# A four-stage network on one core: an attention step of two heads by 512 queries in place of four heads by 256

## The chip, the cores and the metric

The kernel runs on one core of a Trainium2 chip. Five engines work beside each other, each through its own list of instructions in order: TensorE (PE; its weight loads are listed as PEld), VectorE (DVE), ScalarE (ACT), GpSimd (POOL) and SyncE (SP, which here only issues DMAs). They meet through semaphores. The metric is the device time of one execution in microseconds; less is better.

## The reference

The program is four residual stages on `x` of 8 batches x 512 tokens x 256 channels, each followed by a layer norm: attention with 16 heads of 16 channels and a linear distance bias (ALiBi), a LoRA mixture, linear attention, and a mixture of experts. The change touches the first stage only:

```
qkv = (x @ Wqkv + bqkv).reshape(B, L, 3, n_heads, head_dim)
q, k, v = qkv[:, :, 0], qkv[:, :, 1], qkv[:, :, 2]
scores = jnp.einsum('bqhd,bkhd->bhqk', q, k) / math.sqrt(head_dim)
bias = -jnp.abs(pos[None, :] - pos[:, None])
scores = scores + slopes[None, :, None, None] * bias[None, None]
probs = jax.nn.softmax(scores, axis=-1)
out = jnp.einsum('bhqk,bkhd->bqhd', probs, v).reshape(B, L, D)
x = _layernorm(x + out @ Wout + bout)
```

with B = 8, L = 512, D = 256, n_heads = 16, head_dim = 16.

## The kernel before

Attention runs batch by batch; one batch is a `row` of 32 units. A row has four quads (q = 0 to 3) of four heads each, and a quad has eight units (u = 0 to 7). Batch 0 and batch 7 are written out, batches 1 to 6 are a loop on every engine. In the text (q, u) is unit u of quad q.

One unit is one score tile of 128 keys by 1024 (head, query) columns. Here `kt = u // 2` is the tile of 128 keys and `f = u % 2` the half of 256 queries; all four heads of the quad take part. The four heads stand in two groups of partitions, e = 0 at partitions 0 to 63 and e = 1 at 64 to 127 (`side(e)`), and in each group two heads one behind the other (jj = 0, 1). So a score product has 64 rows and uses one half of TensorE's array, e = 0 the lower and e = 1 the upper. The steps around it are:

- **Scores** (`scores`, L447 to L474): four products of 256 columns into two PSUM banks of `ps_sc`; `ps_sc` has four banks, two for each of two units in flight. In quad 0, whose biases are steep, the block near the diagonal gets a correction by further products with a selection matrix (`pick_half`): four of 256 columns (`near_hi`, L466) and four of 128 (`near_lo`, L471), in the one half f that holds the diagonal block, so in the units u = 0, 2, 5 and 7.
- **Row maxima** (`maxima`, L476): two products of 512 columns per unit (48 rows, one for each half of the array) into a ring of three banks (`ps_ring`), of the quad that comes two later; DVE reduces each to a column (L625). Their transpose (`mt`, L429) goes back through a DMA as a row of the score operand (`mneg` into `qs`, L243).
- **Exponential**: ACT takes both banks, 1024 columns, into `probs[:, kt, f, :]` (L581) and raises `exp_done`.
- **Bend** (`bend`, L369): in the quads 1 to 3 POOL multiplies the 128 x 4 x 128 block at the diagonal of key tile kt by a table, after the exponential of the unit that holds it.
- **Output** (`pv`, L432): for each kt four products over the columns of `probs`, behind the units u = 4 and 6 (kt = 0, 1) and u = 0 and 2 of the quad after (kt = 2, 3).

Between the units stand the jobs of the batch that follows, at places given by `JOBS`: four projections `qk`, two halves of `v`, four `mt`. ACT copies a finished `qk` to `q32`; POOL splits it into a high and a low part (`split`, L345), at places given by `SPLITS`:

```
SPLITS = {(1, 1): (1,), (2, 0): (2,), (2, 2): (3,)}
...
for kt in range(KT):
    bend(b, q, kt)
    if not last:
        for w in SPLITS.get((q, kt), []):
            split(b + 1, w, False)
```

So split 1 of the next batch stands behind the bend of q = 1, kt = 1 in POOL's list. SP waits for its high part (`max_stack_loads`, L223, `hi_done`) and then issues four DMAs that set up `qm` and `km` for the maxima of the next batch; PE needs them at the first product of unit (2, 0) (`mstack_in`, L479). The other operands (`stack_loads`) are twelve DMAs per pair of quads. SP's list is in order, too.

Of the kernel before, what the change touches and what calls it, by code (L numbers as in the profile page):

```python
# [24 lines left out]
ALU = mybir.AluOpType  # L25
AX = mybir.AxisListType

B, L, D = 8, 512, 256
H, HD = 16, 16
P = 128  # L30
# [5 lines left out]
VW = 32  # L36
# [24 lines left out]
def attention_phase(nc, ctx, block_ctx, a, ident, arena, io, o_dram, rec_dram, slots_dram, zero_done):  # L61
# [150 lines left out]
    def side(e):  # L212

        return 64 * e
# [120 lines left out]
    def _(pool):  # L335
# [33 lines left out]
        def bend(b, q, kt):  # L369

            f = kt // 2
            pool.wait_ge(exp_done, 2 * KT * (NQ * b + q) + 2 * kt + f + 1)
            cut = slice(P * (kt % 2), P * (kt % 2) + P)
            block = probs[:, kt, f, :].rearrange("p (j c) -> p j c", j=QUAD)[:, :, cut]
            pool.tensor_tensor(block, block, near_exp[:, q - 1, kt // 2, :, :], ALU.mult).then_inc(bent, 1)  # L375
# [33 lines left out]
    def _(pe):  # L409
# [22 lines left out]
        def pv(t, q, kt, first):  # L432
# [9 lines left out]
            for j in range(QUAD):  # L442
                m = pe.matmul(ps_o[VW * j:VW * j + VW, :].rearrange("p (f c) -> p f c", f=2), v[:, kt, QUAD * q + j, :],  # L443
                              probs[:, kt, :, HALF * j:HALF * j + HALF], start=kt == 0, stop=kt == KT - 1)
            m.then_inc(pv_done, 1)

        def scores(b, q, u, first):  # L447

            kt, f = u // 2, u % 2
# [5 lines left out]
            bank = [ps_sc[:, 2 * f + e, :].rearrange("p (j c) -> p j c", j=2) for e in range(2)]  # L455
            on_diagonal = q == 0 and f == kt // 2
            for jj in range(2):
                for e in range(2):
                    m = pe.matmul(bank[e][:, jj, :], ks[side(e):side(e) + 64, 2 * q + jj, P * kt:P * kt + P],  # L459
                                  qs[side(e):side(e) + 64, 2 * q + jj, HALF * f:HALF * f + HALF],  # L460
                                  start=jj == 0, stop=not on_diagonal, skip_group_check=True)
            if on_diagonal:
                cols = slice(P * (kt % 2), P * (kt % 2) + P)
                for half in range(2):
                    for e in range(2):
                        pe.matmul(bank[e][:, :, cols], pick_half[side(e):side(e) + 64, half, :],  # L466
                                  near_hi[side(e):side(e) + 64, kt // 2, half, :, :],
                                  start=False, stop=False, skip_group_check=True)
                for half in range(2):
                    for e in range(2):  # L470
# [1520 lines left out]
```

## Time and profile before

| | us |
|---|---|
| three runs, median | 1329.5 |
| three runs, lowest and highest | 1326.96 and 1335.85 |
| profiled execution | 1334.0 |
| its span, first to last instruction | 1332.4 |

The profile is one execution with every instruction's start and length. Starts are in microseconds from the first instruction; a product's length holds its way through the array, so products that lie one behind the other overlap in the list, and what PE really does is read from the distance of their starts. A row in the text's view of order in time ends in a bracket with the idle time before it and what ended that. The granted clock of TensorE is given as a share of 2.4 GHz: 1.00 is 2.4 GHz, 0.50 is 1.2 GHz. Attention lies at about 60 to 500 us; a batch of the loop takes some 54.7 us.

### The profile page before, as it was taken

To read this page: it belongs to the slowest core of one execution; us is meant where nothing else is said; L and a number is where in the kernel's file an instruction comes from. 1 tells how busy PE (TensorE), PEld (TensorE's weight loads), DVE (VectorE), ACT (ScalarE), POOL (GpSimd) and SP (SyncE) were. 2 spreads that over 40 slices of the span, in tenths; PEclk is the share of its full clock that TensorE was granted. 3 is DMA by queue.
4 is the path that set the end of the run, shared out by engine and by line. 5 is a ranking of instruction groups with operands and counts; after the bars stand their busy time and mean duration, and the time that the engine had idled before them with its cause. 6 is when DMAs were issued, how large, how long until landed. Compare 5 with 4: busy or idle time off the path is not lost. (4 is left out here: it accounts for less than half of the span.)

```text
span 1332.4 us, 23560 instructions
## 1 busy us (share of the span) xinstructions
PE 1169.6 (88%) x6708; PEld 796.8 (60%) x6709; DVE 768.6 (58%) x1839; ACT 570.3 (43%) x882; POOL 439.8 (33%) x382
## 2 busy tenths in 40 slices
PE   4599999999999985799999986983999999999885
PEld 3255555555555534687788875552666666666553
DVE  4577787787877833588788873621322222222587
ACT  3066676666767771232233220320333333333353
POOL 4044544445444344422233110578000000000675
PEclk8599999999999996899999996896999999999897
DMA  7935967869678563333221110672112222222454
GB/s 148 119 65 120 149 122 137 154 130 145 124 128 162 117 178 121 121 95 96 93 89 54 48 50 16 223 242 94 48 63 63 65 65 64 66 64 66 121 175 139
DMA packets 90283, 144.63 MB, mean 109 GB/s; under 512 B 13744, under 2 KB 53808, under 8 KB 89792
## 3 DMA queue, kind: packets, MB, share of 16 engines
q1 hardware_dynamic: 78880, 107.32, 37.4%
q0 software_dynamic: 11360, 36.78, 8.8%
q8 instruction: 22, 0.36, 0.1%
q14 instruction: 21, 0.17, 0.0%
HBM read 65.94 MB, written 44.30 MB: 83 GB/s over the span
## 5 line engine op out<-in xcount | busy, mean ns | idle before, releaser
L625 DVE TENSOR_REDUCE mx<-ps_ring 128x1 f32<-128x512 f32 x512 | 325.2, 684 | 93.6 <-PE ps_ring L481 89.4
L581 ACT ACTIVATE probs<-ps_sc 128x1024 f32<-128x1024 f32 x256 | 255.2, 1025 | 153.7 <-PE ps_sc L459 92.0
L481 PE MATMUL ps_ring<-km,qm 48*128 48x512 f32 x512 | 204.3, 479 | 26.7 <-DMA km<-qkhi 18.5
L1665 PE MATMUL ps_up<-expert_w,xT 128*128 (+1 forms) x416 | 202.0, 609 | 12.4 <-ACT xT L1721 12.4
L1681 PE MATMUL ps_y<-expert_w,hT 128*128 (+1 forms) x832 | 202.1, 387 | 3.2 <-ACT hT L1733 3.2
L459 PE MATMUL ps_sc<-qs,ks 64*128 64x256 f32 x1024 | 169.1, 306 | 16.9 <-DMA qs<-mneg 14.9
L481 PEld LDWEIGHTS ps_ring<-km,qm 48*128 48x128 f32 x512 | 98.3, 194 | 140.0 <-DVE mx L625 78.0
L375 POOL TENSOR_TENSOR probs<-probs,near_exp 128x512 f32<-128x512 f32 x96 | 122.8, 1282 | 148.6 <-ACT probs L581 148.6
L1646 POOL DMA_INDIRECT io<-routed_scratch,slot x64 | 62.6, 978 | 326.3 <-DMA routed_scratch<-yrow 306.3
L1681 PEld LDWEIGHTS ps_y<-expert_w,hT 128*128 128x128 f32 x832 | 153.3, 194 | 21.4 <-ACT hT L1733 3.7
L1817 DVE TENSOR_TENSOR pre<-ps_up,arena 128x512 f32<-128x512 f32 x104 | 71.8, 691 | 149.1 <-PE ps_up L1665 146.6
L443 PE MATMUL ps_o<-probs,v 128*32 128x512 f32 x1024 | 137.8, 610 | 1.6 <-POOL probs L375 1.5
L1733 ACT COPY hT<-ps_h 128x512 f32<-128x512 f32 x104 | 61.0, 586 | 176.9 <-PE ps_h L1673 176.9
L459 PEld LDWEIGHTS ps_sc<-qs,ks 64*128 64x128 f32 x1024 | 117.4, 189 | 28.1 <-DMA qs<-mneg 14.9
L1665 PEld LDWEIGHTS ps_up<-expert_w,xT 128*128 128x128 f32 x416 | 72.6, 195 | 66.0 <-issue 51.3
L1721 ACT COPY xT<-ps_x 128x256 f32<-128x256 f32 x104 | 38.7, 372 | 114.2 <-PE ps_x L1657 113.5
L1824 DVE TENSOR_TENSOR yrow<-ps_y,b 128x256 f32<-128x256 f32 x72 | 30.6, 424 | 87.9 <-PE ps_y L1681 87.9
L1657 PEld LDWEIGHTS ps_x<-ident,xrow 128*128 128x128 f32 x208 | 29.9, 145 | 83.3 <-issue 55.3
L1633 POOL DMA_INDIRECT slots_scratch<-x_all,slot x64 | 62.1, 970 | 30.4 <-issue 18.9
L1727 ACT ACTIVATE hid<-pre 128x512 f32<-128x512 f32 x104 | 65.7, 632 | 5.9 <-DVE pre L1817 5.9
L1673 PE MATMUL ps_h<-ident,hid 128*128 128x128 f32 x416 | 63.1, 275 | 1.9 <-ACT hid L1727 1.9
L1657 PE MATMUL ps_x<-ident,xrow 128*128 128x128 f32 x208 | 41.1, 280 | 26.2 <-DMA xrow<-slots_scratch 22.1
(216 smaller groups left out, 1648.5 us busy)
## 6 DMA issues: line engine op xcount, KB each, us to landing
slots_scratch<-zeros POOLq DMA_DIRECT2D x8, 1152.0 KB, 5.6
xrow<-slots_scratch SPq DMA_DIRECT2D x72, 128.0 KB, 2.0
routed_scratch<-yrow SPq DMA_DIRECT2D x72, 128.0 KB, 1.7
qs<-qkhi SPq DMA_DIRECT2D x64, 128.0 KB, 5.8
ks<-qkhi SPq DMA_DIRECT2D x64, 128.0 KB, 6.2
o_scratch<-oT SPq DMA_DIRECT2D x32, 256.0 KB, 3.2
expert_w<-in_rw_dram POOLq DMA_DIRECT2D x16, 512.0 KB, 4.9
xS<-in_xT_dram SPq DMA_DIRECT2D x8, 512.0 KB, 3.3
```

The lines of the kernel that those rows point to most:

```text
L375: pool.tensor_tensor(block, block, near_exp[:, q - 1, kt // 2, :, :], ALU.mult).then_inc(bent, 1)
L443: m = pe.matmul(ps_o[VW * j:VW * j + VW, :].rearrange("p (f c) -> p f c", f=2), v[:, kt, QUAD * q + j, :], probs[:, kt, :, HALF * j:HALF * ...
L459: m = pe.matmul(bank[e][:, jj, :], ks[side(e):side(e) + 64, 2 * q + jj, P * kt:P * kt + P], qs[side(e):side(e) + 64, 2 * q + jj, HALF * f: ...
L481: pe.matmul(ps_ring[:, bank, :], qm[side(e):side(e) + SUB + HD, 2 * q + jj, P * qt:P * qt + P], km[side(e):side(e) + SUB + HD, 2 * q + jj, ...
L581: act.activation(probs[:, kt, f, :], ps_sc[:, 2 * f:2 * f + 2, :].rearrange("p a b -> p (a b)"), ACT.Exp).then_inc(exp_done, 1)
L625: dve.tensor_reduce(mx[:, q % 2, c:c + 1], ps_ring[:, bank, :], AX.X, ALU.max, negate=True).then_inc(mx_done, 1)
L1657: m = pe.transpose(ps_x[:, P * k:P * k + P], xrow[:, par, P * k:P * k + P], ident[:, :])
L1665: m = pe.matmul(ps_up[:, par, :], xT[:, k, :], w1[:, e, k, :], start=k == 0, stop=k == KC - 1)
L1673: m = pe.transpose(ps_h[:, par, P * c:P * c + P], hid[:, P * c:P * c + P], ident[:, :])
L1681: m = pe.matmul(ps_y[:, par, 0:D], hT[:, c, :], w2[:, e, c, :], start=c == 0, stop=c == FC - 1)
L1727: act.activation(hid[:, :], pre[:, :], ACT.Gelu).then_inc(gelu_done, 1)
L1817: dve.tensor_tensor(pre[:, :].rearrange("p (o f) -> p o f", o=1), ps_up[:, par:par + 1, :], b1[:, e, :], ALU.add).then_inc(up_free, 1)
```

## The change

A unit is now one key tile, one jj (two heads, one in each half of the array) and all 512 queries. Its scores are two products of 512 columns, the one of the upper half (e = 1) written first, so that in the list the halves alternate: maximum e = 0, score e = 1, score e = 0, maximum e = 1. `probs[:, kt, jj, :]` holds two heads by 512 queries, and `pv` reads 512 columns in one piece. The diagonal block of a key tile now lies in both units of that tile. So in quad 0 all eight units have corrections, each of 128 columns: four products for jj = 0 (`near_hi`) and eight for jj = 1 (`near_hi` and `near_lo`). And `bend` waits for the second unit of its key tile in all cases: for kt = 0 and 1 it waited for the first before (f = kt // 2 = 0), for kt = 2 and 3 for the second already. Its block has the form 128 x 2 x 2 x 128 and as many elements as before.

```diff
@@ -368,11 +368,10 @@
 
         def bend(b, q, kt):
 
-            f = kt // 2
-            pool.wait_ge(exp_done, 2 * KT * (NQ * b + q) + 2 * kt + f + 1)
-            cut = slice(P * (kt % 2), P * (kt % 2) + P)
-            block = probs[:, kt, f, :].rearrange("p (j c) -> p j c", j=QUAD)[:, :, cut]
-            pool.tensor_tensor(block, block, near_exp[:, q - 1, kt // 2, :, :], ALU.mult).then_inc(bent, 1)
+            pool.wait_ge(exp_done, 2 * KT * (NQ * b + q) + 2 * kt + 2)
+            block = probs[:, kt, :, :].rearrange("p j (e c) -> p e j c", e=2)[:, :, :, P * kt:P * kt + P]
+            factor = near_exp[:, q - 1, kt // 2, :, :].rearrange("p (e j) c -> p e j c", e=2)
+            pool.tensor_tensor(block, block, factor, ALU.mult).then_inc(bent, 1)
 
         x_low(0)
         for w in range(2):
@@ -440,37 +439,35 @@
                 if not first:
                     pe.wait_ge(o_copied, t)
             for j in range(QUAD):
-                m = pe.matmul(ps_o[VW * j:VW * j + VW, :].rearrange("p (f c) -> p f c", f=2), v[:, kt, QUAD * q + j, :],
-                              probs[:, kt, :, HALF * j:HALF * j + HALF], start=kt == 0, stop=kt == KT - 1)
+                e, jj = j // 2, j % 2
+                m = pe.matmul(ps_o[VW * j:VW * j + VW, :], v[:, kt, QUAD * q + j, :],
+                              probs[:, kt, jj, L * e:L * e + L], start=kt == 0, stop=kt == KT - 1)
             m.then_inc(pv_done, 1)
 
         def scores(b, q, u, first):
 
-            kt, f = u // 2, u % 2
+            kt, jj = u // 2, u % 2
             if u == 0:
                 pe.wait_ge(mrow_in[q], 16 * b + 16)
                 pe.wait_ge(stack_in[q // 2], 192 * b + 192)
             if not (first and q == 0 and u < 2):
                 pe.wait_ge(exp_done, unit(b, q, u) - 1)
-            bank = [ps_sc[:, 2 * f + e, :].rearrange("p (j c) -> p j c", j=2) for e in range(2)]
-            on_diagonal = q == 0 and f == kt // 2
-            for jj in range(2):
-                for e in range(2):
-                    m = pe.matmul(bank[e][:, jj, :], ks[side(e):side(e) + 64, 2 * q + jj, P * kt:P * kt + P],
-                                  qs[side(e):side(e) + 64, 2 * q + jj, HALF * f:HALF * f + HALF],
-                                  start=jj == 0, stop=not on_diagonal, skip_group_check=True)
-            if on_diagonal:
-                cols = slice(P * (kt % 2), P * (kt % 2) + P)
+            bank = [ps_sc[:, 2 * jj + e, :] for e in range(2)]
+            near = q == 0
+            for e in (1, 0):
+                m = pe.matmul(bank[e], ks[side(e):side(e) + 64, 2 * q + jj, P * kt:P * kt + P],
+                              qs[side(e):side(e) + 64, 2 * q + jj, :], start=True, stop=not near, skip_group_check=True)
+            if near:
+                cols = slice(P * kt, P * kt + P)
                 for half in range(2):
                     for e in range(2):
-                        pe.matmul(bank[e][:, :, cols], pick_half[side(e):side(e) + 64, half, :],
-                                  near_hi[side(e):side(e) + 64, kt // 2, half, :, :],
-                                  start=False, stop=False, skip_group_check=True)
-                for half in range(2):
-                    for e in range(2):
-                        m = pe.matmul(bank[e][:, 1, cols], pick_half[side(e):side(e) + 64, half, :],
-                                      near_lo[side(e):side(e) + 64, kt // 2, half, :],
-                                      start=False, stop=half == 1, skip_group_check=True)
+                        m = pe.matmul(bank[e][:, cols], pick_half[side(e):side(e) + 64, half, :],
+                                      near_hi[side(e):side(e) + 64, kt // 2, half, jj, :],
+                                      start=False, stop=half == 1 and jj == 0, skip_group_check=True)
+                        if jj == 1:
+                            m = pe.matmul(bank[e][:, cols], pick_half[side(e):side(e) + 64, half, :],
+                                          near_lo[side(e):side(e) + 64, kt // 2, half, :],
+                                          start=False, stop=half == 1, skip_group_check=True)
             m.then_inc(scores_done, 1)
 
         def maxima(b, q, i, e, bank):
@@ -572,13 +569,13 @@
         def row(b, first, last):
             for q in range(NQ):
                 for u in range(UNITS):
-                    kt, f = u // 2, u % 2
+                    kt, jj = u // 2, u % 2
                     if u == 3 and not (first and q == 0):
                         o_copy(NQ * b + q - 1, first and q == 1)
                     act.wait_ge(scores_done, unit(b, q, u) + 1)
-                    if f == 0 and not (first and q == 0):
+                    if jj == 0 and not (first and q == 0):
                         act.wait_ge(pv_done, KT * (NQ * b + q - 1) + kt + 1)
-                    act.activation(probs[:, kt, f, :], ps_sc[:, 2 * f:2 * f + 2, :].rearrange("p a b -> p (a b)"),
+                    act.activation(probs[:, kt, jj, :], ps_sc[:, 2 * jj:2 * jj + 2, :].rearrange("p a b -> p (a b)"),
                                    ACT.Exp).then_inc(exp_done, 1)
                     if (q, u) == X_SPLIT and not last:
                         x_high(b + 1)
```

On PE, quad 0, units 0 and 1 of the last batch (`waits` names the semaphores that a row waits for; `ps_ring<-km,qm` is a maximum, `ps_sc<-qs,ks` a score, `ps_o<-probs,v` an output product). Before:

```order
L481 MATMUL ps_ring<-km,qm 128x512 [waits mstack_in1,mx_done]
L459 MATMUL ps_sc<-qs,ks 128x256 [waits exp_done,stack_in0,mrow_in0]
L459 MATMUL ps_sc<-qs,ks 128x256 x3
L466 MATMUL ps_sc<-near_hi,pick_half 128x2x128 x4
L471 MATMUL ps_sc<-near_lo,pick_half 128x128 x4
L481 MATMUL ps_ring<-km,qm 128x512 [waits mx_done]
L443 MATMUL ps_o<-probs,v 32x512 [waits bent,exp_done]
L443 MATMUL ps_o<-probs,v 32x512 x3
L481 MATMUL ps_ring<-km,qm 128x512 [waits mx_done]
L459 MATMUL ps_sc<-qs,ks 128x256 [waits exp_done]
L459 MATMUL ps_sc<-qs,ks 128x256 x3
```

The same place in the changed kernel (its lines are numbered one to three less):

```order
L478 MATMUL ps_ring<-km,qm 128x512 [waits mstack_in1,mx_done]
L458 MATMUL ps_sc<-qs,ks 128x512 [waits exp_done,stack_in0,mrow_in0]
L458 MATMUL ps_sc<-qs,ks 128x512
L464 MATMUL ps_sc<-near_hi,pick_half 128x128 x4
L478 MATMUL ps_ring<-km,qm 128x512 [waits mx_done]
L443 MATMUL ps_o<-probs,v 32x512 [waits bent,exp_done]
L443 MATMUL ps_o<-probs,v 32x512 x3
L478 MATMUL ps_ring<-km,qm 128x512 [waits mx_done]
L458 MATMUL ps_sc<-qs,ks 128x512 [waits exp_done]
L458 MATMUL ps_sc<-qs,ks 128x512
L464 MATMUL ps_sc<-near_hi,pick_half 128x128
L468 MATMUL ps_sc<-near_lo,pick_half 128x128
```

The last two rows stand four times over in unit 1. Unit 0 lost its four `near_lo` products and unit 1, which had none, has eight near products; in each unit four scores became two.

On POOL, quad 1 of batch 0 (`qkhi` and `qklo` are the two parts of a split, `probs<-probs,near_exp` is a bend). Before:

```order
L353 CAST qkhi<-q 128x512 [waits stack_in0,qk_free,mstack_in0]
L355 TENSOR_TENSOR qklo<-q,qkhi 128x512 [waits hi_done]
L375 TENSOR_TENSOR probs<-probs,near_exp 128x4x128 [waits exp_done] x2
L353 CAST qkhi<-q 128x512 [waits stack_in0,qk_free,mstack_in0]
L355 TENSOR_TENSOR qklo<-q,qkhi 128x512 [waits hi_done]
```

And in the changed kernel:

```order
L353 CAST qkhi<-q 128x512 [waits stack_in0,qk_free,mstack_in0]
L355 TENSOR_TENSOR qklo<-q,qkhi 128x512 [waits hi_done]
L374 TENSOR_TENSOR probs<-probs,near_exp 128x2x2x128 [waits exp_done] x2
L353 CAST qkhi<-q 128x512 [waits stack_in0,qk_free,mstack_in0]
L355 TENSOR_TENSOR qklo<-q,qkhi 128x512 [waits hi_done]
```

Nothing changed places on POOL. What moved is the value of `exp_done` for which the two bends wait: by the code above, from the first to the second unit of their key tile.

## Rows read from the trace of the kernel before

**Rows 1.** The page's costliest group: busy us, mean ns, idle before and its releaser.

```profile
L625 DVE TENSOR_REDUCE mx<-ps_ring 128x1 f32<-128x512 f32 x512 | 325.2, 684 | 93.6 <-PE ps_ring L481 89.4
```

**Rows 2.** PE in order of time, units (1, 0) and (1, 1) of batch 4.

```profile
301.29 0.50 PE L481 MATMUL ps_ring<-km,qm 48*128 48x512 f32 x1
301.29 0.61 PE L459 MATMUL ps_sc<-qs,ks 64*128 64x256 f32 x3
...
301.96 1.06 PE L443 MATMUL ps_o<-probs,v 128*32 128x512 f32 x8
302.95 0.50 PE L481 MATMUL ps_ring<-km,qm 48*128 48x512 f32 x1
...
303.97 0.39 PE L417 MATMUL ps_ring<-xhi,wqk_lo 128*128 128x512 f32 x1
304.20 0.40 PE L416 MATMUL ps_ring<-xhi,wqk_hi 128*128 128x512 f32 x1
```

**Rows 3.** PE in order of time, unit (0, 7) of batch 4, which has near products.

```profile
298.57 0.50 PE L481 MATMUL ps_ring<-km,qm 48*128 48x512 f32 x1
...
298.92 0.28 PE L466 MATMUL ps_sc<-near_hi,pick_half 64*128 64x256 f32 x1
...
299.04 0.39 PE L466 MATMUL ps_sc<-near_hi,pick_half 64*128 64x256 f32 x2
299.16 0.33 PE L471 MATMUL ps_sc<-near_lo,pick_half 64*128 64x128 f32 x2
...
299.70 0.50 PE L416 MATMUL ps_ring<-xhi,wqk_hi 128*128 128x512 f32 x1
```

**Rows 4.** PE in order of time, start of (1, 3) and of (1, 5).

```profile
307.09 0.50 PE L481 MATMUL ps_ring<-km,qm 48*128 48x512 f32 x1
...
309.80 0.50 PE L481 MATMUL ps_ring<-km,qm 48*128 48x512 f32 x1
```

**Rows 5.** PE in order of time, first product of (2, 0).

```profile
315.94 0.49 PE L481 MATMUL ps_ring<-km,qm 48*128 48x512 f32 x1 [1.07 <-DMA km<-qkhi]
```

**Rows 6.** SP's issues of `qm` and `km`, first and last of four.

```profile
309.04 0.55 SPq L221 DMA_DIRECT2D qm<-qkhi  x1
...
310.92 0.60 SPq L221 DMA_DIRECT2D km<-qkhi  x1
```

**Rows 7.** POOL in order of time, bend of (1, kt 1) and high part of split 1.

```profile
307.18 1.28 POOL L375 TENSOR_TENSOR probs<-probs,near_exp 128x512 f32<-128x512 f32 x1 [1.48 <-ACT probs L581]
308.40 0.61 POOL L353 CAST qkhi<-q 128x512 fp32r<-128x512 f32 x1
```

**Rows 8.** ACT in order of time: copy of `qk` 1, exponentials of (1, 2) and (1, 3).

```profile
305.33 0.69 ACT L544 ACTIVATE q<-ps_ring,bqs 128x512 f32<-128x512 f32 x1 [0.57 <-PE ps_ring L420]
306.08 1.02 ACT L581 ACTIVATE probs<-ps_sc 128x1024 f32<-128x1024 f32 x1
...
307.88 1.94 ACT L581 ACTIVATE probs<-ps_sc 128x1024 f32<-128x1024 f32 x2 [0.19 <-PE ps_sc L459]
```

**Rows 9.** Tile `km`, 85 to 94 us (batch 0).

```profile
DMA to landing us min/median/max: 4.0/4.4/4.9
```

**Rows 10.** Tile `km`, 308 to 317 us (batch 4).

```profile
DMA to landing us min/median/max: 4.1/4.6/5.0
```

**Rows 11.** Stretches: length; busy of PE, PEld, DVE, ACT, POOL; granted clock; DMA; GB/s.

```profile
106.40:108.80 2.40, 0.18 (x1) 0.00 (x0) 1.64 (x3) 1.02 (x1) 1.77 (x2) 1.00 0.94 195
...
110.60:113.90 3.30, 3.30 (x20) 1.85 (x20) 2.48 (x4) 1.94 (x2) 1.28 (x2) 0.50 0.10 11
...
316.00:319.00 3.00, 3.00 (x22) 1.70 (x23) 1.97 (x4) 1.46 (x2) 2.38 (x2) 1.00 1.01 236
```

**Rows 12.** PE in order of time around that wait of batch 0, from (3, 0).

```profile
108.82 0.51 PE L459 MATMUL ps_sc<-qs,ks 64*128 64x256 f32 x4 [2.25 <-DMA qs<-mneg]
...
110.49 0.78 PE L481 MATMUL ps_ring<-km,qm 48*128 48x512 f32 x1
...
114.33 0.28 PE L429 MATMUL ps_ring<-ident,mx 128*16 128x128 f32 x1
```

## The prediction

> **What bounds the kernel now.** I read the page first: of its groups the reduction of the maxima on DVE is the costliest, 512 x 684 ns [rows 1], and attention lies in the first 500 of 1332 us; nothing behind it changes. Then I read one batch of the loop, batch 4 (289 to 344 us), in order of time on PE, and at each product asked whether it starts because the product before it is through or because another engine let it go. Three patterns come out.
>
> First, PE is nearly always the one that is late. A unit starts at 301.29, its output products at 301.96, the next unit at 302.95 [rows 2]: 0.67 us for two maxima and four scores, 0.99 for an output step, with nothing but changes of the array's mode between them. The three scores listed with the maximum at 301.29 start beside it, in the other half of the array, at once [rows 2].
>
> Second, where two units stand without a projection between them, DVE is late: from the start of (1, 3) to that of (1, 5) there are 2.71 us [rows 4]. PE's own work there is one unit and an output step, 1.66, and one unit that follows without change of mode, whose two products of 512 columns per half take 0.23 each (304.20 - 303.97 [rows 2]), 0.46: together 2.12. DVE's four reductions take 4 x 0.684 = 2.74 [rows 1]. So such a pair hides some 0.59 us of PE time.
>
> Third, one wait is for a DMA. The first maximum of (2, 0) starts at 315.94 after 1.07 us of idle PE, released by `km<-qkhi` [rows 5]. Followed back: the last of four issues is at 310.92, the first at 309.04 [rows 6]; the longest of the two `km` loads lands 5.0 us after its issue [rows 10], 310.92 + 5.0 = 315.9. The first issue stands at the end of the cast of split 1, 308.40 + 0.61 = 309.01 [rows 7]. The cast starts where the bend before it ends (307.18 + 1.28 = 308.46), though what it reads, ACT's copy, has been ready since 305.33 + 0.69 = 306.02 [rows 8]. And the bend starts when the exponential of (1, 2) ends, 306.08 + 1.02 = 307.10 [rows 7, 8]. So this chain, exponential, bend, cast, DMA, sets the start of (2, 0) in every batch that loads a successor: seven of eight.
>
> **The change part by part.** *Bend waits for the second unit.* The bend of (1, kt 1) now waits for the exponential of (1, 3). That starts at 307.88 where (1, 2) starts at 306.08 [rows 8]: 1.80 us later. Bend, cast and issues follow at the same distance, since POOL and SP have nothing else there (POOL was idle for 1.48 us before this bend [rows 7]). Does the landing move as far? In batch 0, with no other loads ahead in the queue, `km` lands 4.0 to 4.9 us after its issue [rows 9], in batch 4 behind twelve stack loads after 4.1 to 5.0 [rows 10]: at most 0.1 of the time is the queue's, and that the later issue would save. So PE waits 1.7 us longer, 1.07 becomes 2.8, and 7 x 1.7 = +11.9 us. Its cover is used up already, as the present wait shows. Bounds: 0, if the landing were the queue's alone, and 7 x 1.8 = 12.6. The bends of kt = 0 and of the other quads start later too, but the output step that reads them stands three units behind, and the two later splits wait for ACT or for a bend of kt = 2, whose wait is unchanged: nothing. The bend's new form has as many elements; the trace has no such form, the cast and subtraction next to it cost by elements, so 1.28 again. `mneg` for quad 2, the stores and the stack loads stand behind the four issues on SP and slip by 1.8, as PE does: nothing.
>
> *Corrections in all units of quad 0.* Unit (0, 7), with four `near_hi` and four `near_lo`, takes from 298.57 to 299.70 = 1.13 [rows 3], a unit without them 0.67 [rows 2]: 0.46 for four products in each half, 0.115 each. And 256 columns or 128 makes no difference: starts of `near_hi` lie at 298.92 and 299.04, the `near_lo` follow at 299.16 [rows 3]. So the price goes by products: two per half in a unit of jj = 0 (0.23), four in one of jj = 1 (0.46). Before: 0.46 in the units 0, 2, 5, 7. The differences from u = 0 to 7 are -0.23, +0.46, -0.23, +0.46, +0.23, 0, +0.23, 0, a sum of +0.92 per batch. Units 0 to 2 cancel; 3 and 4 (+0.69) are a pair that waits for DVE and hides 0.59; unit 6 has no such cover. That leaves 0.10 + 0.23 = 0.33, x 8 = +2.6 us. Bounds: 0, if DVE hides all, and 8 x 0.92 = 7.4.
>
> *Two scores instead of four, halves in alternation, output in one piece.* A half of the array has 1024 columns per unit before and after. One product of 512 columns takes 0.23 [rows 2], two of 256 take 2 x 0.12 (distance of the `near_hi` [rows 3]): at most 0.01 per unit, 256 x 0.01 = 2.6, of which the waits for DVE and DMA swallow half or more. I take -1.0; bounds -2.6 and 0. The output step reads as many columns; ACT's instruction is the same.
>
> *The clock.* In batch 0 PE waits 2.25 us for another DMA, until 108.82 [rows 12]; the granted clock is 1.00 in that wait and 0.50 from 110.60 to 113.90 [rows 11], that is 1.2 in place of 2.4 GHz. After the wait of 1.07, which ended at 315.94 [rows 5], it stays at 1.00, from 316 to 319 [rows 11]. The new wait of 2.8 is longer than the one that was followed by the fall, so I expect the fall in most batches. Its price: from (3, 1) to the transpose behind the output step takes 114.33 - 110.49 = 3.84 us at 1.2 GHz [rows 12], a pair of units with output step at 2.4 GHz 2.71 [rows 4]: 1.13. Part of the slow stretch may lie in the wait itself, so I take 1.0 in six of seven batches: +6.0; bounds 0 and 7 x 1.13 = 7.9. The Trainium skill ("TensorE: Matmul & The Clock Gate", section "Loop structure matters more than you think") warns of just this, matmul bursts with a long DMA wait between them. By its rule alone the result would be the +6.0 taken here, and without it the sum is that of the first rival; the trace agrees for the wait of 2.25 us.
>
> **The sum.** On the profiled execution's 1334.0: +11.9 + 2.6 - 1.0 + 6.0 = +19.5, 1353.5. That execution stands 4.5 above the median of the runs, 1329.5. The change is in the same loop for every run, so I put it on the median: 1349.
>
> **The rivals.** *The clock stays.* The wait grows, but PE's clock doesn't fall, as after the wait of 1.07 us [rows 5, 11]: +13.5, 1343. For it: the time of the fall behind 2.25 us may have hung on more than the wait. Against it: 2.8 is longer.
>
> *Not slower: the queue, not the issue, sets the landing.* If the twelve loads ahead held the four loads back, a later issue would land as early as now, the wait stays 1.07 and only corrections and scores are left: +2.6 - 1.0 = +1.6, 1331. It decides as soon as the queue's part of the 5.0 us is 1.8 or more. For it: the twelve stack loads stand ahead of the four on SP's list, and DMA is busy there (share 1.01 from 316 to 319 [rows 11]). Against it: the same loads without anything ahead of them take within 0.1 as long [rows 9, 10].
>
> *Faster: products run in the order of the list.* If PE kept that order, before's unit would run maximum, score, score beside score, score beside score, maximum, with only the middle ones in pairs: 0.23 + 0.12 + 0.12 + 0.23 = 0.70, after the change 0.46, a gain of 0.24 in each unit that doesn't wait for DVE. With half of 256, -31 us, against +19.5: 1318. Against it: a whole unit with its first weight load and its change of mode takes 0.67, less than these streams alone, and a score starts beside the first maximum [rows 2]; the alternation is there already. The Trainium skill (same page, "The mechanism" in the part on row and column tiling) says that matmuls start and end in the list's order; the trace differs, since the list's first score shares the half of the maximum at 301.29, and yet scores start beside that maximum.
>
> **How the numbers follow.** The wait with the clock's fall, 1349: 0.60. The clock stays, 1343: 0.22. The landing stays, 1331: 0.11. Faster: 0.04. Dearer than forecast (corrections at 7.4, a bend form that costs more on POOL, 0.1 us of which makes 0.7 in seven batches): 0.03. The likeliest one's own range comes from its bounds: low 11.9 + 0 - 2.6 + 3 = +12, high 12.6 + 7.4 + 7.9 = +28, 1342 to 1357. For 8 in 10 the low end goes into the gap towards 1331: 1337 to 1358. A measurement of this kernel can tell about 1% from no change, 13.3 us, 1342.8. The first case and the dear one are slower by more, the second lies on the line and I give it half (0.11): 0.74 slower; 0.22 within; 0.04 faster.
>
> **What would show it.** In the profile after: the bend of (1, kt 1) starts behind the exponential of (1, 3), and the cast of split 1 about 1.8 us later against (1, 2)'s exponential; the first maximum of (2, 0) idles 2.7 to 2.9 us for `km`, in seven batches; the granted clock falls to 0.50 shortly after it; a batch of the loop takes 57.5 to 58 us instead of 54.7; a regular unit stays at 0.65 to 0.67, unit (0, 6) takes 0.2 more, and 48 near products stand in each batch. The prediction is wrong if `km` lands no later against PE, if the units before an output step get shorter by 0.1 or more, or if DVE hides the corrections of unit 6 as well and the clock doesn't fall.

## The result, and the profile after

The changed kernel takes 1355.4 us (median of 4 runs, 1354.27 to 1357.38) beside 1331.7 for the kernel before (4 runs): 1.0187 times as long, 95% interval [1.0155, 1.0219]. It is slower by 1.9%. The profiled execution took 1356.07, 22.1 more than that of before.

The chain of [rows 5 to 8] now looks so, again in batch 4. POOL in order of time, the bend of (1, kt 1) and the cast of split 1:

```profile
321.31 1.28 POOL L374 TENSOR_TENSOR probs<-probs,near_exp 128x512 f32<-128x512 f32 x1 [2.84 <-ACT probs L578]
322.53 0.62 POOL L353 CAST qkhi<-q 128x512 fp32r<-128x512 f32 x1
```

ACT, the exponentials of (1, 2) and of (1, 3) with the one after it:

```profile
318.41 1.02 ACT L578 ACTIVATE probs<-ps_sc 128x1024 f32<-128x1024 f32 x1
...
320.21 1.94 ACT L578 ACTIVATE probs<-ps_sc 128x1024 f32<-128x1024 f32 x2 [0.17 <-PE ps_sc L458]
```

SP, the first and the last of the four issues:

```profile
323.17 0.55 SPq L221 DMA_DIRECT2D qm<-qkhi  x1
...
325.05 0.60 SPq L221 DMA_DIRECT2D km<-qkhi  x1
```

Tile `km`, 320 to 331 us, answering to [rows 10]:

```profile
DMA to landing us min/median/max: 4.0/4.4/4.9
```

PE in order of time: unit (0, 7), a regular unit, and the start of (2, 0) up to (2, 1), answering to [rows 3], [rows 2] and [rows 5]:

```profile
310.84 0.50 PE L478 MATMUL ps_ring<-km,qm 48*128 48x512 f32 x1
...
311.69 0.45 PE L478 MATMUL ps_ring<-km,qm 48*128 48x512 f32 x1
...
312.07 0.50 PE L415 MATMUL ps_ring<-xhi,wqk_hi 128*128 128x512 f32 x1
...
315.31 0.50 PE L478 MATMUL ps_ring<-km,qm 48*128 48x512 f32 x1
...
315.98 0.51 PE L415 MATMUL ps_ring<-xhi,wqk_hi 128*128 128x512 f32 x1
...
329.96 0.50 PE L478 MATMUL ps_ring<-km,qm 48*128 48x512 f32 x1 [2.78 <-DMA km<-qkhi]
...
331.13 1.94 PE L443 MATMUL ps_o<-probs,v 128*32 128x512 f32 x8
332.99 0.79 PE L478 MATMUL ps_ring<-km,qm 48*128 48x512 f32 x1
```

And three stretches around that wait, with the columns of [rows 11]:

```profile
327.00:329.90 2.90, 0.18 (x2) 0.00 (x0) 1.27 (x2) 1.02 (x1) 1.26 (x1) 1.00 1.05 177
330.40:333.80 3.40, 3.40 (x16) 0.79 (x13) 1.38 (x2) 1.02 (x1) 0.00 (x0) 0.50 1.07 221
333.80:337.00 3.20, 3.20 (x20) 1.50 (x18) 2.17 (x4) 2.29 (x3) 1.71 (x2) 1.00 1.09 131
```

The reader is to follow one distance through these rows. From the start of the exponential (1, 2) the bend starts 2.90 us later (321.31 - 318.41), where it was 1.10 [rows 7, 8]; the cast 4.12 instead of 2.32; the first issue 4.76 instead of 2.96 [rows 6]. Each is 1.80 later, and the last load lands 4.9 after its issue: 325.05 + 4.9 = 329.95, where PE starts. The bend's new form takes 1.28, as the old one did. The wait of 1.07 has become 2.78, and behind it the granted clock is 0.50: the output step takes 332.99 - 331.13 = 1.86 instead of 0.99.

The table gives the distance from the first exponential of a quad to that of the next, of the traces; batch 7 is taken to the start of its last exponential.

| | batch 0 | batches 1 to 6, sum | batch 2, by quads | batch 7 |
|---|---|---|---|---|
| before | 58.99 | 329.72 | 12.98, 14.67, 13.45, 13.65 | 40.55 |
| after | 62.11 | 351.14 | 13.68, 16.30, 14.97, 13.41 | 41.37 |

Attention before its first exponential is 1.5 shorter and what lies behind batch 7 is 1.8 shorter, so the ledger is -1.5 + 3.1 + 21.4 + 0.8 - 1.8 = +22.0. The two shorter parts run the same code in both kernels, and they vary as much among the fourteen traces of this document: the first exponential starts at 63.7 to 65.5, and what lies behind the last one takes 828.6 to 836.8. So the -3.3 is no doing of the change; inside attention the two traces differ by 25.3. In the loop quad 1 brings the longer wait (+1.6), quad 2 the slow clock (+1.5), quads 0 and 3 together the corrections (+0.70 - 0.24, the last because unit (0, 0) of the next batch has two products per half fewer).

### The profile page after: what moved, and what is told of

It is laid out like the page before. It is cut to its first block and busy times, and to the rows that moved or that the text cites. A ratio compares the mean times of both kernels' runs of the same rounds, so it can differ in the third digit from the quotient of the medians.

```text
span 1354.2 us, 22792 instructions
## 1 busy us (share of the span) xinstructions
PE 1180.6 (87%) x6324; PEld 763.7 (56%) x6325; DVE 772.4 (57%) x1839; ACT 569.6 (42%) x882; POOL 438.6 (32%) x382
## 5 line engine op out<-in xcount | busy, mean ns | idle before, releaser
L478 PE MATMUL ps_ring<-km,qm 48*128 48x512 f32 x512 | 207.1, 487 | 39.3 <-DMA km<-qkhi 31.6
L478 PEld LDWEIGHTS ps_ring<-km,qm 48*128 48x128 f32 x512 | 89.4, 198 | 173.3 <-DVE mx L622 85.2
L458 PE MATMUL ps_sc<-qs,ks 64*128 64x512 f32 x512 | 170.8, 452 | 13.0 <-DMA qs<-mneg 11.9
L1678 PEld LDWEIGHTS ps_y<-expert_w,hT 128*128 128x128 f32 x832 | 153.6, 195 | 21.4 <-ACT hT L1730 3.7
L443 PE MATMUL ps_o<-probs,v 128*32 128x512 f32 x1024 | 142.1, 628 | 1.7 <-POOL probs L374 1.5
L1662 PEld LDWEIGHTS ps_up<-expert_w,xT 128*128 128x128 f32 x416 | 72.5, 195 | 65.5 <-issue 51.1
L458 PEld LDWEIGHTS ps_sc<-qs,ks 64*128 64x128 f32 x512 | 75.1, 192 | 22.0 <-DMA qs<-mneg 12.4
```

The costliest lines, as they stand in the source:

```text
L443: m = pe.matmul(ps_o[VW * j:VW * j + VW, :], v[:, kt, QUAD * q + j, :], probs[:, kt, jj, L * e:L * e + L], start=kt == 0, stop=kt == KT - 1)
L458: m = pe.matmul(bank[e], ks[side(e):side(e) + 64, 2 * q + jj, P * kt:P * kt + P], qs[side(e):side(e) + 64, 2 * q + jj, :], start=True, sto ...
L478: pe.matmul(ps_ring[:, bank, :], qm[side(e):side(e) + SUB + HD, 2 * q + jj, P * qt:P * qt + P], km[side(e):side(e) + SUB + HD, 2 * q + jj, ...
L1662: m = pe.matmul(ps_up[:, par, :], xT[:, k, :], w1[:, e, k, :], start=k == 0, stop=k == KC - 1)
L1678: m = pe.matmul(ps_y[:, par, 0:D], hT[:, c, :], w2[:, e, c, :], start=c == 0, stop=c == FC - 1)
```

## The experiments

Every run stands beside runs of the kernel before on its chip, whose medians are 1331.6 (runs 1 to 4), 1332.4 (5 to 8) and 1331.8 (9 to 12).

**1. The later bend alone, in the kernel before.**

```diff
-            pool.wait_ge(exp_done, 2 * KT * (NQ * b + q) + 2 * kt + f + 1)
+            pool.wait_ge(exp_done, 2 * KT * (NQ * b + q) + 2 * kt + 2)
```

> The kernel before with one edit: the bends wait for the second unit of their key tile, as in the changed kernel; scores, corrections and output as before. Theory (the bend's wait delays split 1, its loads and PE, and the longer wait lets the clock fall): the first maximum of (2, 0) idles 2.7 to 2.8 us in place of 1.07, seven falls of the clock, +11.9 for the waits and +7 to +10 for the clock, 1351 to 1354 against 1331.7. Rival A (the score products and corrections make the changed kernel slow, the wait is incidental): within 4 us of before. Rival B (the wait grows but the clock's fall costs nothing): +11.9, 1343.6.

Measured 1346.2, 1.0123 [1.0092, 1.0153]. PE in order of time, the first maximum of (2, 0) in batch 4:

```profile
325.94 0.50 PE L481 MATMUL ps_ring<-km,qm 48*128 48x512 f32 x1 [2.77 <-DMA km<-qkhi]
```

The wait is that of the changed kernel, the clock is at 0.50 for a stretch behind it in all seven batches, and a loop batch takes 57.94 (quads 12.98, 16.34, 14.97, 13.65). So the one line makes 3.2 of the 3.6 us per batch. The total is 5 below the expectation. In part that is because batch 0 grows by only 0.4 and the batches 3 and 5 by 2.4: there the kernel before waits for `mneg` at (3, 0) (2.25 [rows 12], and about 0.7 in each of the other two, as their third quads of 14.16 and 14.22 show; for batch 5 the profile names an exponential as what ended the wait, but in run 9, where `mneg` is moved, that quad too takes 13.45), and those waits go when PE comes later. Attention as a whole grows by 18.2 in this trace; what lies behind it, the same code, takes 4.7 less than in the trace of before. The total alone is nearer to rival B, 1343.6, than to the theory. What speaks against that rival is the trace: the third quads, in which the slow stretches lie, take 14.97 in place of 13.45.

**2. The changed kernel, with split 1 one bend earlier.**

```diff
-SPLITS = {(1, 1): (1,), (2, 0): (2,), (2, 2): (3,)}
+SPLITS = {(1, 0): (1,), (2, 0): (2,), (2, 2): (3,)}
```

> The changed kernel with split 1 of POOL moved ahead of the bend of (1, kt 1) (behind the bend of kt 0). Theory: km lands before PE needs it, the wait of 2.77 goes to nothing in seven batches (-19) and the falls of the clock behind it with it (-8 to -10): 1326 to 1329, so not slower than before. Rival A (scores and corrections): it stays at 1345 or more.

Measured 1350.7, 1.014 [1.0104, 1.0176]: the expectation missed by 22. The wait for `km` did shrink, and its slow clock went, but a new wait of 1.6 to 2.3 came in six of seven batches, at the first score of (3, 0), in five of them with a slow clock behind it. PE in order of time, batch 4:

```profile
341.54 0.79 PE L458 MATMUL ps_sc<-qs,ks 64*128 64x512 f32 x2 [2.24 <-DMA qs<-mneg]
```

**3. The changed kernel, with PE busy during the wait.** Ten products that nothing reads stand ahead of the first maximum of (2, 0); `warm` is an argument of `maxima` that is set in quad 2.

```diff
             if i == 0 and e == 0:
+                if warm:
+                    for _ in range(10):
+                        pe.matmul(ps_ring[:, bank, :], whi[:, 0, 0, :], xhi[:, 0, :], start=True, stop=True)
                 pe.wait_ge(mstack_in[q // 2], 64 * b + 64)
```

> The changed kernel with ten products of 512 columns, whose result is overwritten, on PE ahead of the first maximum of (2, 0), so that PE is busy for some 2.4 us of the wait; the loads land when they did. It adds work and leaves nothing out. Theory (idle PE lets the clock fall, and the fall costs 1.0 to 1.4 in each of seven batches): no clock of 0.50 behind that wait, 1345 to 1348. Rival (the slow stretch costs nothing, since DVE and the loads set the pace there): falls gone, time at 1355 within 2.

Measured 1350.5, 1.0134 [1.0103, 1.0165], 2.5 above the expectation. The granted clock stays at 1.00 through the batches 1 to 6, and the batches 1 to 4 take 56.8 instead of 58.3: 1.5 us is what one slow stretch costs. PE in order of time, from the ten products of batch 4 to the step behind them (the output step takes 333.13 - 332.13 = 1.00), and the stretch of the batches 1 to 6 with the columns of [rows 11]:

```profile
328.44 2.57 PE L478 MATMUL ps_ring<-xhi,wqk_hi 128*128 128x512 f32 x10
331.29 0.50 PE L481 MATMUL ps_ring<-km,qm 48*128 48x512 f32 x1 [0.28 <-DMA km<-qkhi]
...
332.13 1.06 PE L443 MATMUL ps_o<-probs,v 128*32 128x512 f32 x8
333.13 0.50 PE L481 MATMUL ps_ring<-km,qm 48*128 48x512 f32 x1
```

```profile
131.70:473.30 341.60, 333.58 (x2245) 165.33 (x2244) 261.74 (x427) 226.85 (x252) 157.71 (x139) 1.00 0.74 132
```

Batch 0 lost 5.6 again (67.70 beside 62.11), 2.0 in its first quad and 3.6 in its fourth, behind a wait for `mneg` of 2.65 us. The stretch after that, with the columns of [rows 11]:

```profile
113.00:123.20 10.20, 9.40 (x35) 3.69 (x36) 4.54 (x8) 4.22 (x5) 1.59 (x2) 0.50 0.23 32
```

**4. The kernel before, with split 1 one bend earlier** (the edit of run 2).

> The kernel before with split 1 moved ahead of the bend of (1, kt 1). Theory: the wait of 1.07 for km goes as well, 7 x 1.07 to 7 x 1.24 = -7.5 to -8.7: 1323 to 1324. Rival (another wait, for mneg of quad 2 or a score operand, takes its place at once): 1331.

Measured 1342.9, 1.0084 [1.0059, 1.011]: slower where faster was expected. Tile `km`, 309 to 321 us:

```profile
DMA to landing us min/median/max: 6.3/6.7/7.2
```

PE in order of time around (3, 0), and then two stretches:

```profile
333.34 0.39 PE L481 MATMUL ps_ring<-km,qm 48*128 48x512 f32 x1
335.66 0.79 PE L459 MATMUL ps_sc<-qs,ks 64*128 64x256 f32 x4 [1.93 <-DMA qs<-mneg]
```

```profile
333.50:335.60 2.10, 0.23 (x2) 0.00 (x0) 1.69 (x3) 1.02 (x1) 1.51 (x2) 1.00 0.94 212
335.70:342.40 6.70, 6.70 (x33) 2.84 (x33) 3.18 (x5) 2.98 (x3) 1.90 (x3) 0.50 0.43 44
```

`km` was issued 2.2 us earlier and took 7.2 instead of 5.0 to land [rows 10]. Counted from the batch's first exponential the last of the four lands at 26.73; in the kernel before at 26.72. So in the kernel before two limits fall on one point: the issue, and the twelve stack loads ahead in the queue, which land until 22.3, with the four behind them about 1.1 apart (311.48 less the batch's start of 289.17, and 315.89 for the last). The new wait has the same root on the other side: `mneg` for quad 3 is issued behind the twelve stack loads of the next batch, and these now land 1.05 apart instead of 0.95 (batch 4; in the kernel before 0.80 to 1.02 in the batches 2 to 6, and 1.01 or more just in those two, 3 and 5, that wait for `mneg`). Why they do is not settled; runs 8 to 12 take `mneg` out of their way instead.

**5. The kernel before, with 48 near products.** Each `near_hi` of 256 columns becomes two of 128.

```diff
-                        pe.matmul(bank[e][:, :, cols], pick_half[side(e):side(e) + 64, half, :],
-                                  near_hi[side(e):side(e) + 64, kt // 2, half, :, :],
-                                  start=False, stop=False, skip_group_check=True)
+                        for jj in range(2):
+                            pe.matmul(bank[e][:, jj, cols], pick_half[side(e):side(e) + 64, half, :],
+                                      near_hi[side(e):side(e) + 64, kt // 2, half, jj, :],
+                                      start=False, stop=False, skip_group_check=True)
```

> The kernel before with each of its four near_hi products per diagonal unit written as two of 128 columns, so 48 near products per batch in place of 32, in the same four units and with the same columns. Theory (the price goes by products, 0.115 us each per half of the array): +0.23 us in each of the units (0,0), (0,2), (0,5), (0,7), one of which DVE may hide, so +0.7 to +0.9 per batch and a time of 1336 to 1339 beside 1331.6 for before. Rival (the price goes by columns): the two halves cost what the one did, 1331 to 1333.

Measured 1341.9, 1.0065 [1.0036, 1.0093] (7 runs, 1336.24 to 1347.66). In quad 0 of a loop batch the trace shows +0.77 and in quad 3 +0.24 for unit (0, 0) of the next batch, 1.0 in all; the theory's 4 x 0.23 is 0.92, so DVE hides nothing here. The price goes by products: the columns are the same. The total is 3 above the expectation, by the third quads of the loop (13.7 to 14.2 beside 13.45 in five of the six) and by batch 0 (63.14 beside 58.99), most of it in its first quad (17.77 beside 13.95). That quad lies for the most part under a clock of 0.50, and it is long wherever there are 48 near products: 15.4 to 18.2 in the nine traces with 48, 13.7 to 14.0 in the five with 32.

**6. The changed kernel, with the corrections in turn.**

```diff
-                        if jj == 1:
+                    if jj == 1:
+                        for e in range(2):
                             m = pe.matmul(bank[e][:, cols], pick_half[side(e):side(e) + 64, half, :],
```

> The changed kernel with the corrections of a jj = 1 unit listed hi e0, hi e1, lo e0, lo e1 in place of hi e0, lo e0, hi e1, lo e1, so that the halves of the array take turns in the list. Theory (the list's pairs on one half hold the other half back by one product, 0.1 us, in each jj = 1 unit): unit (0,7) takes 1.13 instead of 1.23, a loop batch is 0.2 to 0.4 shorter than 58.35, and the time is 1352 to 1354 beside 1355.4 for after. Rival (the order within the corrections means nothing): 1355 to 1356, unit (0,7) stays at 1.23.

Measured 1348.9, 1.0145 [1.0103, 1.0188] (1345.37 to 1357.96), 3 below the expectation. PE in order of time, unit (0, 7) of batch 4:

```profile
308.68 0.50 PE L479 MATMUL ps_ring<-km,qm 48*128 48x512 f32 x1
...
309.43 0.44 PE L479 MATMUL ps_ring<-km,qm 48*128 48x512 f32 x1
...
309.80 0.50 PE L415 MATMUL ps_ring<-xhi,wqk_hi 128*128 128x512 f32 x1
```

The unit takes 1.12 (309.80 - 308.68) where the changed kernel took 1.23; its second maximum starts after 0.75 instead of 0.85. A loop batch takes 57.88, 0.45 less, which is all that the corrections had cost: quad 0 takes 13.23, 0.25 more than before, and quad 3 0.24 less. In the traced execution the clock, too, does not fall in the batches 4 and 6, although PE waits 2.78 and 2.77 for `km` in them; their third quads take 1.3 and 1.5 less for it (13.64 and 13.45 beside 14.95 in batch 3). That was the fastest of the four runs; whether the clock spared the others as well, no trace shows.

**7. The changed kernel, with its scores in the other order.**

```diff
-            for e in (1, 0):
+            for e in (0, 1):
                 m = pe.matmul(bank[e], ks[side(e):side(e) + 64, 2 * q + jj, P * kt:P * kt + P],
```

> The changed kernel with the scores listed e = 0, e = 1 in place of e = 1, e = 0: maximum e0, score e0, score e1, maximum e1, so that the halves no longer alternate in the list. Theory (the halves run beside each other whatever the list says, so the alternation gave nothing): 1354 to 1357, a loop batch of 58.3 and a regular unit of 0.65 to 0.67 as in the changed kernel. Rival (a product waits until the one ahead of it in the list has its half): 0.23 more in every unit that does not wait for DVE, some 128 of 256, so about 1380 or more, a regular unit of 0.88 to 0.90.

Measured 1356.5, 1.0189 [1.0164, 1.0214], as the changed kernel. PE in order of time, a regular unit:

```profile
316.54 0.50 PE L478 MATMUL ps_ring<-km,qm 48*128 48x512 f32 x1
316.55 0.73 PE L458 MATMUL ps_sc<-qs,ks 64*128 64x512 f32 x2
316.88 0.40 PE L478 MATMUL ps_ring<-km,qm 48*128 48x512 f32 x1
317.21 0.50 PE L415 MATMUL ps_ring<-xhi,wqk_hi 128*128 128x512 f32 x1
```

It takes 0.67 (317.21 - 316.54), as in the changed kernel (315.98 - 315.31) and before [rows 2]: the alternation in the list gives nothing. The Trainium skill ("TensorE: Matmul & The Clock Gate", "The mechanism") says that matmuls start and end in the list's order. By it the score of the upper half could not start ahead of the one listed before it, which shares the half of the maximum, and this unit would be longer by one stream of 512 columns; the trace differs.

**8. The changed kernel, split 1 early and `mneg` between the halves of the stack loads.** `stack_loads` gets an argument that names the halves e it issues; to the edit of run 2 comes:

```diff
-                stack_loads(b + 1, 0, False)
+                stack_loads(b + 1, 0, False, (0,))
             mrow_load(3, NQ * b + 3)
+            if not last:
+                stack_loads(b + 1, 0, False, (1,))
```

> The changed kernel with split 1 one bend earlier (as in the second run) and, on SP, the load of mneg for quad 3 between the two halves of the twelve stack loads instead of behind them. Theory (the second run lost its gain because mneg stood behind twelve loads that the queue spaced by 1.06 us, and PE's waits for it were followed by a slow clock): the wait for mneg at (3,0) is gone, no fall of the clock behind it, a loop batch of 54.8 to 55.2 and a time of 1328 to 1332. Rival (mneg lands late for another reason, or the wait moves to another load): a wait of over 1 us stays at (3,0) or appears at (0,0), and the time stays over 1343.

Measured 1328.9, 0.9961 [0.9942, 0.998]. PE in order of time, the starts of (2, 0) and (3, 0) in batch 4:

```profile
314.89 0.50 PE L480 MATMUL ps_ring<-km,qm 48*128 48x512 f32 x1 [0.75 <-DMA km<-qkhi]
...
328.04 0.39 PE L480 MATMUL ps_ring<-km,qm 48*128 48x512 f32 x1
328.04 0.62 PE L460 MATMUL ps_sc<-qs,ks 64*128 64x512 f32 x2
```

The wait at (3, 0) is gone and 0.75 is left at (2, 0); the clock does not fall in the loop, and a loop batch takes 54.85. So these two moves take back all of the change's loss, and run 2 missed because of `mneg`. What they are worth without the change is the next run's question.

**9. The same two edits in the kernel before.**

> The kernel before with both edits of the eighth run (split 1 one bend earlier, mneg for quad 3 between the halves of the stack loads). Control for what the change itself is worth once no wait grows. Theory: km still lands at 26.7 us after the batch's first exponential, so its wait of 1.07 stays; the waits for mneg (batches 0, 3 and 5 of before) go; a loop batch of 54.7 everywhere, 1324 to 1329, that is 0 to 5 below the eighth run's 1328.9 (the corrections). Rival (the new form of the step has a gain of its own in the units): slower than the eighth run, 1331 or more.

Measured 1324.3, 0.9952 [0.993, 0.9975], 4.6 below run 8. So the kernel before gains by the same two moves, 7.5 beside its own runs. A loop batch takes 54.74 beside 54.85; PE still waits 1.1 at (2, 0). Most of the difference is batch 0's first quad, 13.70 beside 18.17, the quad that run 5 showed to be dear with 48 near products: there the clock, at 0.50 from about 24 us on, rises at 71.2 us here and at 78.8 in run 8.

**10. The changed kernel, with only the queue cleared.** The split stays where the change left it; to the second edit of run 8 comes:

```diff
             if not first:
+                stack_loads(b, 1, False, (0,))
                 o_store(NQ * b - 1)
             mrow_load(1, NQ * b + 1)
             if not first:
-                stack_loads(b, 1, False)
+                stack_loads(b, 1, False, (1,))
```

> The changed kernel with its split where the change left it, but with the first six of the stack loads of quads 2 and 3 issued at the batch's start, ahead of the output's store and of mneg for quad 1, and mneg for quad 3 between the halves of the other stack loads; so the queue is empty ahead of the four qm/km loads. Theory (at this place the issue sets the landing, not the queue): km lands as late as in the changed kernel, 6.7 after the first of the four issues, PE waits 2.7 to 2.8 for it, the clock falls behind it, and the time is 1352 to 1357. Rival (the queue holds km back here too): a wait of 1.3 or less, 1340 or less.

Measured 1354.7, 1.0198 [1.0153, 1.0243], as the changed kernel. PE in order of time, then tile `km` from 320 to 331 us:

```profile
329.96 0.55 PE L481 MATMUL ps_ring<-km,qm 48*128 48x512 f32 x1 [2.80 <-DMA km<-qkhi]
```

```profile
DMA to landing us min/median/max: 4.0/4.4/4.9
```

With the queue empty ahead of them the four loads land no sooner after their issue. In the changed kernel the wait is the issue's alone.

**11 and 12. Both moves, and `mneg`'s:** the edits of runs 2, 8 and 10 together, in the changed kernel (with the corrections in turn) and in the kernel before.

> The changed kernel with all of it: split 1 one bend earlier, the stack loads of quads 2 and 3 begun at the batch's start, mneg for quad 3 between the halves of the other stack loads, corrections in turn. Theory (issue and queue each set the landing of km, so moving both takes the wait away): no idle PE of over 0.4 at (2,0), no fall of the clock in the loop, a loop batch of 53.5 to 54.0, 1318 to 1323. Rival (a third limit holds km, or the loads at the batch's start make mneg for quad 1 late): the batch stays at 54.4 or more, 1325 or more.

> The kernel before with the same three moves of splits and loads. Theory: its wait of 1.07 for km goes in seven batches and the waits for mneg in batches 0, 3 and 5; a loop batch of 53.6 to 53.9, 1317 to 1322, so the change and the kernel before differ by at most 3 once nothing waits for a DMA. Rival as in the eleventh run: 1325 or more.

Measured 1320.4, 0.9933 [0.9898, 0.9968], and 1316.8, 0.9905 [0.987, 0.994]. Run 12 in order of time on PE, the start of (2, 0) in batch 4, and tile `km` from 298 to 309 us:

```profile
306.88 0.39 PE L484 MATMUL ps_ring<-km,qm 48*128 48x512 f32 x1
...
307.12 0.47 PE L484 MATMUL ps_ring<-km,qm 48*128 48x512 f32 x1
```

```profile
DMA to landing us min/median/max: 4.0/4.4/4.8
```

The first maximum of (2, 0) follows the last of (1, 7) after 0.24, with no wait. The issue is 2.2 earlier as in run 4, and now the landing is too. Loop batches take 53.72 and 53.77 (quad 1 13.63 and 13.67). Without waits for DMAs the two forms of the step cost the same in the loop; what is left between the runs is 3.5 where at most 3 was expected. Inside attention the two traces differ by 3.8, and batch 0's first quad (17.90 beside 13.98, again with 48 and with 32 near products) makes all of it. Run 12 is faster than both kernels.

## Why the prediction came out as it did

It said 1349 for 1355.4, slower by the wait and the clock behind it. Its steps, one by one:

- **The wait for `km`, +11.9: right.** The seven waits add up to 19.5 beside 7.45 before, +12.05. Run 1 shows the one line that makes them, runs 8 and 11 that they go when split and loads move, and run 10 that the later landing is the issue's. So the rival that the queue sets the landing is refuted for a later issue. The step behind it, that at most 0.1 of the 5.0 is the queue's, holds only in that direction: run 4 shows that an earlier issue gains nothing, since the queue's limit lies at the same point.
- **The clock, +6.0: right in kind, mis-sized.** The prediction took 1.0 in six of seven batches. The clock fell in all seven. In the loop a fall costs about 1.5 (run 3), and 3.0 in batch 5, where the stretch at 0.50 was longer. The third quads of the loop grew by 8.3 in sum and the second ones by 0.4 more than their waits, 8.7 in all; it would be 1.5 more, had the slow clock not covered the two waits for `mneg` of the batches 3 and 5. In batch 0 the slow clock put about 2 us into the third quad, but there it took the place of the wait of 2.25 [rows 12], which is gone (15.58 beside 15.55). The price of 1.13 worked out from rows had been taken down to 1.0 because part of the slow stretch might lie in the wait; in the loop it lies behind it (0.50 from 330.4, the wait ends at 329.96). The rival that the clock stays falls with this.
- **Corrections, +2.6: mis-sized.** The batches 1 to 7 show +3.4, a loop batch 0.46 instead of 0.33. That the price goes by products is shown by run 5. What the step left out is the list's order in a jj = 1 unit (0.1 in run 6's unit). With the corrections in turn 16 more products cost nothing (0.25 - 0.24), 0.3 less than the step's sum; the runs don't trace that further. The step took batch 0 at the loop's price; its first quad grew by 2.25 (below).
- **Scores and halves, -1.0: not seen.** A regular unit takes 0.67 before, after and in run 7, and the quads 1 and 2 of run 11 are 0.05 shorter than those of run 12 in a loop batch, which would be 0.4 in eight. The rival that the list's order decides, with its -31, falls with that too. One reading behind it was too strong: "x3" in [rows 2] gives the start of the first of three products, so only one score starts beside the maximum at 301.29, the next ones at 301.52 and 301.63. That one is enough against the rival.
- **Not forecast, -2.1 in sum:** batch 0 beside its wait +1.2 (its first quad +2.25, the near products under a clock that is at 0.50 from about 23 us on and rises at 74.4 instead of 73.0; its second +0.45, as the clock falls before the wait's end; its fourth -1.5, where the slow clock behind the wait of 2.25 [rows 12] is gone), -1.5 ahead of attention's first exponential, -1.8 behind attention. The last two are the same code, so it is luck that they bring the total nearer to the forecast.

The sum is 12.05 + 8.7 + 3.4 - 2.1 = 22.05, against the forecast's 19.5; in attention alone it is 25.3. The clock's price is the largest part of the difference. Of the 6.4 us between 1349 and 1355.4 another 2.2 is the base: the median of before is 1331.7 over these four runs and was 1329.5 in the forecast.

What stays open: why the stack loads of run 4 land 1.05 apart where the kernel before has 0.80 to 1.02, and what sets the time at which the clock of batch 0 rises: it is at 71.2 to 73.3 us in the five traces with 32 near products, at 73.4 to 79.8 in the nine with 48, in run 5 (the kernel before) as in the changed forms. No run separates the products' own cost there from that of the later rise.

## What to carry to other kernels

When a change makes an instruction wait for a later event, follow what stands behind it in its engine's list down to the DMAs it releases: a wait that looks free on POOL was paid in full by TensorE, and then once more by the clock. Before a load is pulled forward, work out two limits, its issue plus its landing time and the landing of what is ahead in the queue; in the kernel before, where both stood at one point, moving the issue alone gave nothing (run 4); in the changed kernel clearing the queue alone gave nothing (run 10) and the issue alone took the wait from 2.78 to the 0.75 that the queue sets (run 8); moving both took the whole wait away (runs 11 and 12). And look at which small load stands behind a row of large ones: moving it between them was worth some 22 us (run 8 beside run 2). Last, compare forms with the waits taken out of both: against the kernel before the changed one lost 24 us, with the loads moved in both, and its corrections in turn, it lost 3.5 (runs 11 and 12).

## What the runs showed of the hardware

- Of 48 waits of PE between 1.93 and 2.90 us in attention, whatever they were for, 45 were followed within 2 us by a granted clock of 0.50 (in eight of these, as in batch 0 of the changed kernel, it came within the last us of the wait); of the 45 waits of 0.7 to 1.62 none was. The three exceptions are 2.09 in run 4 and 2.77 and 2.78 in run 6. Ten products in the wait that nothing reads kept the clock at 1.00 (run 3).
- The halves of the array run apart over a whole unit of scores and maxima (run 7, 0.67 in either order), but two short products behind one another on one half delayed the other half by 0.1 (run 6). How far ahead of the list one half may run is not settled.
- Loads of 128 KB on one queue land 0.80 to 1.1 us apart once they are queued (the two dozens of stack loads of a batch, kernel before). With nothing ahead of it the first of the twelve lands 3.4 after its issue in batch 4, and of four issued in a row the first lands after 3.3 and the last after 4.9 (changed kernel, batch 4). The first dozen of that batch before, 1.09 apart, so takes the queue for some 13 us of 54.7.
